# A transformer block with routed experts on one core: three ScalarE steps placed one tile later, and another order of scores and maxima in the attention

## What was changed

Two things. In `beside_tiles` and `ending` the ScalarE part of three steps gets a step of its own: AC (the copy of the turned attention block out of its slot), XC (the second copy of x1 and the copy of the turned x1 out of its slot) and RE (the router's exponential). Beside the tiles these stand one tile behind AT, XT and the router's first two steps, and the router's later steps move back a tile too, in four groups of five; in the frames (`ending`) their place in ScalarE's order stays what it was. And `frame` no longer puts the scores of a frame's first six items ahead of the maxima of the same step, except in unit (0, 2) of the batch bodies, where the next batch's queries are rotated. A frame without maxima is not changed by this, nor is the half frame that begins at item six.

```diff
-def frame(db, g, maxima, extra, start=0, stop=NE, late=0, scores_first=E_HALF):
+def frame(db, g, maxima, extra, start=0, stop=NE, late=0, scores_first=0):
...
-    frame0 = {5: [one("AT")], 7: [one("O", 0)], 8: [one("O", 1), one("L", 0), one("L", 1), one("L", 2), one("LS")],
-              13: [one("L", 3), one("L", 4), one("LP"), one("L", 5), one("L", 6)], 19: [one("XT")]}
+    frame0 = {5: [one("AT"), one("AC")], 7: [one("O", 0)], 8: [one("O", 1), one("L", 0), one("L", 1), one("L", 2), one("LS")],
+              13: [one("L", 3), one("L", 4), one("LP"), one("L", 5), one("L", 6)], 19: [one("XT"), one("XC")]}
     frame1 = merge({0: [one("LG", 0)], 1: [one("LG", 1)], 11: [one("CT")] + rank},
-                   {2 + i: choice[3 * i:3 * i + 3] for i in range(8)})
+                   {2: choice[:2] + [one("RE")] + choice[2:3]}, {2 + i: choice[3 * i:3 * i + 3] for i in range(1, 8)})
...
-    return (frame(0, 2, maxima_of(0, 3), merge(output_steps(0, 2, False), queries_plan(1), fetched, scatters(-1, 11)))
+    return (frame(0, 2, maxima_of(0, 3), merge(output_steps(0, 2, False), queries_plan(1), fetched, scatters(-1, 11)),
+                  scores_first=E_HALF)
...
-    steps += frame(1, 0, first[M_HALF + LEAD:], extra, stop=E_HALF, scores_first=0)
+    steps += frame(1, 0, first[M_HALF + LEAD:], extra, stop=E_HALF)
...
-    chain = {0: [("N", 0, NG - 1, 1)], 2: [one("AT")], 4: [one("O", 0)], 5: [one("O", 1)], 6: [one("L", 0), one("L", 1)],
+    chain = {0: [("N", 0, NG - 1, 1)], 2: [one("AT")], 3: [one("AC")], 4: [one("O", 0)], 5: [one("O", 1)], 6: [one("L", 0), one("L", 1)],
              7: [one("L", 2), one("LS")], 9: [one("L", 3)], 10: [one("L", 4), one("LP")], 12: [one("L", 5)], 13: [one("L", 6)],
-             14: [one("XT")], 16: [one("LG", 0)], 17: [one("LG", 1)], 23: [one("CT")]}
-    choice = {18 + i: [one("R", m) for m in range(max(0, 5 * i - 2), min(5 * i + 3, CHOICE_STEPS))] for i in range(5)}
+             14: [one("XT")], 15: [one("XC")], 16: [one("LG", 0)], 17: [one("LG", 1)], 23: [one("CT")]}
+    choice = merge({18: [one("R", 0), one("R", 1)], 19: [one("RE")]},
+                   {20 + i: [one("R", 2 + 5 * i + j) for j in range(5)] for i in range(4)})
...
-                    if kind == "R" and m == 2:
+                    if kind == "RE":
                         act.wait_ge(rt_chain, RT * b + 2)
                         nc.scalar.activation(rt[1][:, :, :], rt[0][:, :, :], ACT.Exp).then_inc(rt_exp, 1)
-                    if kind == "XT":
+                    if kind == "XC":
                         act.wait_ge(x1_done, b + 1)
                         nc.scalar.activation(x1[1][:, :, 0:D], x1[0][:, :, 0:D], ACT.Copy).then_inc(x1_twin, 1)
-                    if kind in ("AT", "XT"):
+                    if kind in ("AC", "XC"):
+
+                        turned_at = next(x[4] for x in steps if x[0] == kind[0] + "T" and x[1:4] == (db, g, m))
+                        s, used = slot_of(b, turned_at)
                         act.wait_ge(filled[s], used + 1)
-                        nc.scalar.activation(attnT[:, :], flat, ACT.Copy).then_inc(left[s], 1)
+                        nc.scalar.activation(attnT[:, :], slot[s][:, :, :].rearrange("p a c -> p (a c)"), ACT.Copy).then_inc(left[s], 1)
```

## The program it belongs to

```python
def attn(x, Wq, Wk, Wv, Wo):
    q, k, v = (einsum('bsi,io->bso', x, W) as (B, H, S, dk) for W in (Wq, Wk, Wv))
    q, k = apply_rope(q), apply_rope(k)
    scores = where(causal, einsum('bhqd,bhkd->bhqk', q, k) / dk ** 0.5, -inf)
    out = einsum('bhqk,bhkd->bhqd', softmax(scores), v)
    return einsum('bsi,io->bso', out as (B, S, D), Wo)

def ffn(h, Wr, W1, W2):                      # E = 8, F = 512
    g = softmax(h @ Wr)
    top2_w, top2_idx = top_k(g, 2)
    top2_w = top2_w / sum(top2_w)
    hid = relu(einsum('bsh,ehf->bsef', h, W1))
    expert_out = einsum('bsef,efh->bseh', hid, W2)
    return sum(expert_out[top2_idx] * top2_w)

x = layernorm(x + attn(x, ...))
x = layernorm(x + ffn(x, ...))
```

## Where the time went without the edit

| | |
|---|---|
| time, median of 3 runs | 785.89 us (785.41 to 788.59) |
| profiled execution, its own time | 786.47 us |
| its span in the trace | 784.7 us |
| mean granted TensorE clock | 0.953 of full speed |
| TensorE matmul busy | 703.6 us (90%) |
| VectorE busy | 545.6 us (70%) |
| ScalarE busy | 434.5 us (55%) |
| GpSimd busy | 272.5 us (35%) |
| shares of the chain of waits that ended last | TensorE 62%, VectorE 20%, GpSimd 7%, ScalarE 5% |

### Profiler output for the unedited kernel

How to read it: one execution, slowest core, us unless ns; L and a number is a source line. 1 busy time by engine, 2 the same in 40 slices (tenths; PEclk the granted TensorE clock), 3 DMA queues, 4 the chain that set the end, 5 groups by cost and what they waited for, 6 DMA issues and landing times.

```text
span 784.7 us, 19174 instructions
## 1 busy us (share of the span) xinstructions
PE 703.6 (90%) x7212; PEld 433.6 (55%) x7212; DVE 545.6 (70%) x933; ACT 434.5 (55%) x546; POOL 272.5 (35%) x345
## 2 busy tenths in 40 slices
PE   6889988999989899999989999989999999999990
PEld 3544444445453444455444445444445989999990
DVE  7887788786868877775887786777771435522764
ACT  1126654665645465655555665646577646666750
POOL 4430022000803272043134600705400554777672
PEclk9679999999989999998999999989999999999996
DMA  4315333222000243020004322000402222233823
GB/s 126 77 29 115 94 114 69 45 54 43 15 3 2 42 106 71 6 55 3 2 3 87 89 46 53 6 3 22 144 3 53 76 62 62 87 100 98 231 89 114
DMA packets 45738, 49.01 MB, mean 62 GB/s; under 512 B 7025, under 2 KB 35697, under 8 KB 45649
## 3 DMA queue, kind: packets, MB, share of 16 engines
q1 hardware_dynamic: 39932, 36.30, 19.8%
q0 software_dynamic: 4544, 9.38, 3.4%
q10 hardware_dynamic: 1172, 2.11, 1.0%
HBM read 16.99 MB, written 13.47 MB: 39 GB/s over the span
## 4 chain that ended last, share of the span: by engine, by line
PE 62%; DVE 20%; POOL 7%; ACT 5%; issue 3%; DMA 1%; ACTq 1%; SPq 0%; POOLq 0%; DVEq 0%
PE opsum L917 14%; DVE negm L1297 12%; PE slot L1001 10%; PE slot L1079 9%; PE slot L974 8%; PE opsum L1094 4%; PE slot L1094 4%; ACT probs L1196 4%; POOL wide_rope L587 3%; PE slot L985 2%; PE slot L1018 2%; PE slot L1012 1%; PE opsum L941 1%; PE slot L1032 1%; PE slot L1045 1%
## 5 line engine op out<-in xcount | busy, mean ns | idle before, releaser
L1297 DVE TENSOR_REDUCE negm<-slot 128x2 f32<-128x1024 f32 (+2 forms) x320 | 354.8, 1118 | 101.1 <-PE slot L985 81.5
L1196 ACT ACTIVATE probs<-slot 128x1024 f32<-128x1024 f32 (+1 forms) x320 | 297.6, 939 | 229.7 <-PE slot L1012 121.3
L917 PE MATMUL opsum<-probs,vaug 128*32 128x256 f32 (+3 forms) x2304 | 184.9, 405 | 2.3 <-ACT probs L1196 2.2
L1611 POOL DMA_INDIRECT y_rows<-xT,xins x78 | 80.6, 1033 | 97.3 <-DVE xT L1360 85.6
L974 PE MATMUL slot<-early,stq 62*128 62x512 f32 (+3 forms) x384 | 77.0, 429 | 12.0 <-DMA stq<-parts 6.2
L974 PE MATMUL slot<-stk,stq 62*128 62x512 f32 (+3 forms) x384 | 75.3, 417 | 12.9 <-DVE negm L1297 10.5
L1001 PE MATMUL slot<-stq,early 64*128 64x512 f32 (+3 forms) x384 | 79.5, 438 | 6.8 <-DVE negm L1297 3.3
L1079 PE MATMUL slot<-xinT,parts 128*128 128x128 f32 x624 | 83.4, 277 | 0.2 <-issue 0.2
L917 PEld LDWEIGHTS opsum<-probs,vaug 128*32 128x32 f32 x2304 | 49.1, 109 | 56.4 <-issue 38.4
L1001 PE MATMUL slot<-stq,stk 64*128 64x512 f32 (+3 forms) x384 | 77.8, 432 | 1.6 <-ACT probs L1196 1.6
L1079 PEld LDWEIGHTS slot<-xinT,parts 128*128 128x128 f32 x624 | 75.9, 192 | 1.7 <-DVE xinT L1348 1.0
(11 more groups left out here) (197 smaller groups left out, 796.9 us busy)
## 6 DMA issues: line engine op xcount, KB each, us to landing
stq<-parts SPq DMA_DIRECT2D x116, 64.0 KB
xins<-x_rows SPq DMA_DIRECT2D x78, 65.0 KB, 1.8
stk<-parts SPq DMA_DIRECT2D x64, 64.0 KB
early<-parts SPq DMA_DIRECT2D x52, 64.0 KB
yk<-y_rows SPq DMA_DIRECT2D x6, 512.0 KB, 4.6
w1s<-in_L_ffn_W_dram SPq DMA_DIRECT2D x1, 2048.0 KB, 10.1
stq<-mrow SPq DMA_DIRECT2D x126, 4.0 KB
x_rows<-blank SPq DMA_DIRECT2D x30, 65.0 KB, 2.3
```

The lines of the kernel that those rows point to most:

```text
L917: mm = nc.tensor.matmul(opsum[half][32 * h:32 * h + 32, 512 - w + first:512 - w + last], vaug[g][:, j, h, :], probs[k % RING][:, bank, col ...
L1196: nc.scalar.activation(probs[m % RING][:, :, 0:wide], slot[s][:, :, 0:wide], ACT.Exp, scale=SCALE).then_inc(left[s], 1)
L1297: nc.vector.tensor_reduce(dst, src, AX.X, ALU.max, negate=True).then_inc(left[s], 1)
L1611: nc.gpsimd.indirect_dma_start(y_rows, bass.IndirectOffsetOnAxis(ap=xin[k % XB][:, D:D + 1].bitcast(U32), axis=0), y[k % YB], None).then_i ...
```

## On the chip

The kernel now needs 1.3% less time.

| | before | after |
|---|---|---|
| time, median of 6 runs | 785.96 us (783.26 to 789.41) | 775.62 us (772.6 to 781.34) |
| profiled execution | 786.47 us, span 784.7 us | 772.6 us, span 770.9 us |
| its mean granted TensorE clock | 0.953 | 0.959 |

The ratio is 0.987 (95% interval 0.9825 to 0.9916): faster by 1.3%, 10.3 us between the medians. The profiled execution of after is the shortest of its six, so it flatters the change; the six differ with the clock, from 781.34 us at 0.939 to 772.6 us at 0.959.

What follows compares the result with a forecast made beforehand. The prediction took TensorE to set the pace in the expert tiles, held up by ScalarE's program order. From 785.9 us it took 4.1 us (tiles) and 1.6 us (attention order), giving 780.2 us, range 774.5 to 785.5.

Steps and rivals of the forecast that it cites:

- The tiles: Expert tiles: TensorE's three waits behind ScalarE, 1.20 + 1.20 + 1.70 = 4.10 us, all go, up to the end.
- One step: Expert tiles: one tile later, after about 1.2 us of ready ScalarE work, the awaited block is there.
- The order in the attention: Attention, 11 frames: maxima ahead of scores in the first six steps saves 0.15 us a frame, 1.6 us; the uncertain term.
- two scores in a row at a frame's start: Attention frames: the new order removes these back-to-back scores; part of the 0.15 us allowed for a frame.
- two sets of maxima in a row in its middle: Attention frames: the new order removes these back-to-back sets; part of the 0.15 us allowed for a frame.
- The other side: Frame starts: later scores starve ScalarE and value products, 0.8 us in each of 11 frames, giving 790.6 us; slower 0.09.

## Review

### Why the prediction was right in its direction and its range, and where it was short

The change made the kernel 1.3% faster (ratio 0.987, 0.9825 to 0.9916; 785.96 to 775.62 us). The main cause is two parts of nearly equal size that add, each of which takes waits from TensorE: in the expert tiles those for a relu, in the attention those that go when VectorE gets its sets of maxima one score sooner. With the three ScalarE steps of the expert tiles moved alone the kernel took 779.27 us (ratio 0.9924, 0.9892 to 0.9956); with the order of scores and maxima changed alone it took 780.49 us (0.992, 0.9891 to 0.995); the product is 0.9845. The forecast was 780.2 us in a range from 774.5 to 785.5, so the measured time lies in the range, and the gain was 1.8 times the 5.7 us forecast.

**The tiles: right about the wait, a little small in its price.** The prediction said that ScalarE, working in program order, stood in front of a relu that was ready, that TensorE waited for that relu three times, 4.10 us in all, and that one tile later all of it would be gone. It is gone: from the turn of tile 2 to that of tile 20 TensorE's idle time went from 4.11 us to 0. One step did not come as said: the block that ScalarE copies was to be there by then, but ScalarE still waits 1.05, 0.22 and 1.07 us for the three. That costs nothing, because the relu has already gone ahead. ScalarE's order shows in the trace before: the relu of tile 1 ran at 609.22 us, behind the copy that began at 607.77 us, though its products began at 604.88 us and take 1.06 us:

```profile
604.88 1.06 PE L1079 MATMUL slot<-xinT,parts 128*128 128x128 f32 x8
```
```profile
607.77 1.03 ACT L1210 ACTIVATE tcos<-slot 128x1024 f32<-128x1024 f32 x1 [2.20 <-PE slot L1022]
608.70 0.62 ACT L1156 ACTIVATE parts<-w1s 128x512 f32 x1
609.22 0.59 ACT L1216 ACTIVATE parts<-slot 128x512 f32<-128x512 f32 x1
```

The Trainium skill, "TensorE: Matmul & The Clock Gate", Part 1, "Architectural detail", says that ScalarE's queue is strictly first in, first out; the trace agrees. The stretch itself shrank by 4.98 us (44.66 to 39.68 us, this part alone). The missing 0.9 us is in how a stall was priced. Groups of eight products start 0.89 us apart when they follow each other, while each is listed with 1.06 us; idle time is counted from the end of the longer figure, and the first group behind a stall takes about 0.1 us more (1.15). So each stall cost its idle time plus an estimated 0.27 us (0.17 + 0.1): 4.1 + 3 x 0.27 = 4.9 us. The Trainium skill, "Perfetto Trace Analysis", section "Tensor Engine Instruction", says that the profiler estimates a matmul's end instead of observing it; the 0.9 us fit that.

**The order in the attention: this was the mis-sized term.** The prediction allowed 0.15 us for each of 11 frames (a frame is one unit's 20 score items), 1.6 us in all; the order alone was worth 0.8% of the time, about 6 us (4 to 8.5 by the interval). Its reason was wrong as well. It named two scores in a row at a frame's start, and two sets of maxima in a row in its middle. The second stay: in both kernels the sets of items 5 and 6 stand next to each other ahead of score 6. And the first are worth little. In a stretch at the full clock, from the middle of one frame to the middle of the next, which took 32.43 us before and 31.72 us after, moving only the first two sets of maxima, so that no frame begins with two scores, gave 32.31 us (two scores then follow each other at its second item); leaving those two and moving only the later ones gave 31.79 us. What gains is that VectorE gets the sets of items 2 to 4 one score sooner. TensorE's waits in the first six items of that second frame fell from 1.11 to 0.41 us. Two of them, 0.52 us, went altogether: one for a slot late in the six items (0.16 us) and one for VectorE's last step before the turned attention block (0.36 us). With only the first two sets moved the waits were 0.98 us, with only the later ones 0.57. The stretch comes three times in the kernel, always at the full clock, and all three agree: with only the first two sets moved it took 32.31, 32.31 and 32.58 us, with only the later ones 31.81, 31.79 and 31.80, where before took 32.43, 32.43 and 32.41 and the whole change 31.73, 31.72 and 31.99. The whole kernel agrees as well, at one clock: by an estimate, a straight line through the times of all runs against their mean clock, the first two sets add nothing to the three ScalarE steps (5.4 us of gain with them, 5.9 without), and the later ones bring it to 9.7 us. How the gain divides over the other frames was not taken apart. With the three frames around the router's products left in the old order the kernel took 776.0 us, hardly more than with the whole change, but that is from four runs.

**The other side did not come.** The prediction's strongest way to a slower kernel was that later scores would starve ScalarE at each frame's start, 0.8 us a frame. With the order alone the kernel was 0.8% faster, so nothing of that size happened.

**What the two profiles overstate.** Between them lie 13.8 us of span, 3.5 us more than between the medians. The profiled execution after had a higher clock; the mean clock of its six runs, 0.953, is no higher than that of before (0.954 to 0.956 in three sets of runs). The change's gain over many runs is therefore not a gain in clock, though in the two traces most of the 13.01 us between them in the attention go with it (9.18 us less busy time of TensorE).

### What to carry to other kernels

Where engines walk one list of steps, an engine that must wait for something should first do the ready work behind it: here one place further back in the list was worth 0.8%, and nothing was taken away. When slots go round a ring, ask at each place which engine the wait is for, and hand that engine its work a step sooner; count the waits over a whole stretch that doesn't depend on the order, since a mark inside it moves with the order. And compare the mean clock over many runs before believing a difference between two profiles.

### What the runs showed of the hardware

TensorE's granted clock can change with the order of small steps. In the six items around the router's products, in the second of three passes, it was 0.77 of full speed with the scores ahead of the maxima (15.12 us), 1.00 with the maxima ahead (12.01 us), and 0.62 with only the first two scores ahead (17.59 us). The first pass agrees (0.78, 1.00 and 0.62). In the third it was 0.88, 0.87 and 0.77, and there a kernel with the same order in the attention as before had 0.62, so the order does not settle it. Why the clock falls there is not shown. These are means of stretches in which the clock stood at one of two levels, as in the trace of before ahead of, during and behind the fall (busy time of each engine, then the clock):

```profile
362.95:366.40 3.45, 2.98 (x40) 2.07 (x38) 1.62 (x3) 2.05 (x2) 0.00 (x0) 1.00 0.00 0
366.60:373.20 6.60, 6.60 (x45) 3.86 (x47) 2.64 (x8) 2.37 (x4) 0.00 (x0) 0.50 0.02 6
373.50:378.07 4.57, 4.37 (x60) 2.39 (x56) 4.30 (x14) 1.62 (x3) 0.00 (x0) 1.00 0.00 2
```

TensorE was busy for 2.98 of the 3.45 us ahead of the fall, and for all of the 6.60 us at the lower level. The Trainium skill, "TensorE: Matmul & The Clock Gate", Part 1, gives the two levels as 2.4 and 1.2 GHz; the trace agrees with the half (0.50 against 1.00).

One and the same kernel differs between executions by more than either part of this change is worth: the whole change took 781.34 us at a mean clock of 0.939 and 772.6 us at 0.959.
